# The last layer of a graph network turned round: features times weights first, then adjacency tiles as the stationary operand

## The chip, the cores and the metric

The kernel runs on one core of a Trainium2 chip. The metric is device microseconds of one execution; the median of three runs before the change is 409.58 us (409.0 to 409.75). The matrix engine is called TensorE or PE, its weight loads PEld; VectorE is DVE, ScalarE is ACT, GpSimd is POOL, and SyncE is SP, which here only starts transfers.

## The reference, cut to what matters

A graph of 2048 nodes with 256 features per node and a dense 2048 x 2048 adjacency matrix goes through two residual blocks, with a layer norm and a relu ahead of each:

```python
h = jnp.maximum(_layernorm(x, axis=-1), 0.0)
x = x + _L0_gnn_ref(h, adj, W1, W2, W3, W4, W5, W6)   # six times: z = relu(adj @ (z @ w))
h = jnp.maximum(_layernorm(x, axis=-1), 0.0)
x = x + _L1_gnn_ref(h, adj, W)

def _L1_gnn_ref(x, adj, W):
    adj_hat = adj + jnp.eye(n)
    d_inv_sqrt = adj_hat.sum(axis=1) ** (-0.5)
    adj_norm = d_inv_sqrt[:, None] * adj_hat * d_inv_sqrt[None, :]
    return relu(adj_norm @ x @ W)                     # W is 256 x 256, called W7 below
```

## The kernel before, in words

All products with the adjacency matrix are done in float16 with split operands: each float32 number is held as a high half and a low half (`at_hi` and `at_lo` for the transposed and scaled adjacency, `z_hi` and `z_lo` for the features), and each product is the sum of three matmuls, high by low, low by high and high by high (`products`, L882 to L895). Layers 3 and 4 pack both halves into one stationary tile and need two. The transposed adjacency stays in SBUF, 16 chunks of 128 nodes by 2048.

A *tile* below is one quarter of the nodes, 512 of them (`it` or `g` from 0 to 3); a *chunk* is 128 nodes (`j` from 0 to 15). A `unit` (L897) is one tile of one layer: for 16 chunks, the feature chunk (128 x 128) is the stationary operand and 512 columns of the adjacency chunk move, so a unit is 48 matmuls of 512 columns. Its sum is in one PSUM bank and comes out transposed, features by nodes. Functions can be hung into a unit ahead of a given chunk (`slots`): small products, or transposes, that belong to the tile before. Each engine carries out its own program strictly in its written order, with semaphores between engines. There is no planner.

In the first layer (L962) the products are 256 columns wide, and fp32 transposes of the next adjacency rows lie between them: four transposes after every two chunks.

Layer 6 works on the features first with adjacency and then multiplies by W6 (128 x 256). For every tile DVE scales the sum into `pT` (L735), ACT writes its high half (L394) and DVE its low half (L730) into `gT`. PE multiplies the four chunks of 128 nodes by both halves of W6: 12 matmuls of 256 columns into `work2`, PSUM banks 0 and 1 of `work` (`halves_product`, L923, called from `small_a`, L946). ACT takes the relu (L401, the tile `x6`), DVE adds it to x (L743), takes the statistics (L746, L749), POOL takes a power (L273), and DVE makes `rstd` and `nbias` (L753, L754). ACT then writes y, four relus with these as scale and bias (L406), and DVE splits it into halves (`split_y`, L757). y already has the column factor of the normalised adjacency in it.

The last layer is done in the order (A + I) y, then W7. y has 256 features, hence two units per tile, called 7 and 8 in the code (L1036 to L1048). For the identity's share y is transposed on PE with float16 identity matmuls (`y_transposed`, L999), 16 per tile. DVE adds both (`a_plus_i`, L775), ACT and DVE split the result, and PE multiplies it by W7, in two pieces of 12 matmuls of 256 columns per tile (`last_product`, L1010). The last tile's second piece is four fp32 matmuls instead (`very_last_product`, L1018). ACT takes the relu with the row factor (L415), DVE adds it to x (L795), and SP stores (L228), with two chunks of the output stored singly at the end.

The order of PE around the change: layer 6 tile 0, with the tail of layer 5 in it; layer 6 tiles 1 to 3, each with the W6 piece of the tile before at chunk 5; the last layer's first units, with the W6 piece of tile 3 at chunk 5 of the first; y transposes of tile 0 only after 12 chunks of both units; the rest in a loop.

## Time and profile before

| | us |
|---|---|
| median of three runs | 409.58 (409.0 to 409.75) |
| the profiled execution | 409.49 |
| its span | 407.3 |
| PE busy | 396.2 (97%), 2354 matmuls |
| weight loads busy | 239.9 (59%) |
| DVE busy | 167.4 (41%) |
| ACT busy | 149.1 (37%) |
| POOL busy | 22.6 (6%) |

The span is the time from the first to the last instruction in the profile; the execution's own time lies 2.19 us above it. Engines work at the same time, so their busy times do not add up. Matmuls are pipelined: the length that a matmul has in the profile (0.38 us for 512 columns) is from its start to its modelled end, while the next one starts much earlier. The pace is read from start to start. A releaser is what ended an engine's idle time.

### The profile page before, as it was taken

The numbers are of one execution on the slowest core, as the hardware profiler recorded it, in microseconds if no ns is written. First come the engines' busy times: TensorE is split into PE (matmuls) and PEld (weight loads), VectorE is DVE, ScalarE is ACT, GpSimd is POOL, SyncE is SP. The second block draws the span as 40 slices with busy tenths as digits, with TensorE's granted clock in tenths as the row PEclk, the third lists the DMA queues.
The fourth block names the chain that finished last, engine by engine and source line by source line (L and its number), as shares of the span: only waits on it lengthen the run. The fifth ranks groups of instructions, "written<-read, shape, count | busy, mean of one in ns | idle before, by whom it ended". The sixth has DMA issues, their size and how long they took to land.

```text
span 407.3 us, 6870 instructions
## 1 busy us (share of the span) xinstructions
PE 396.2 (97%) x2354; PEld 239.9 (59%) x2354; DVE 167.4 (41%) x406; ACT 149.1 (37%) x211; POOL 22.6 (6%) x46
## 2 busy tenths in 40 slices
PE   5989999999999999999999999999999999999995
PEld 5978999998544455555555444455455555455552
DVE  4859877779511113213113252116556342212323
ACT  3488999996043325233433000012332120010201
POOL 3200100000000000000000200100000000000000
PEclk9799999999999999999999999999999999999999
DMA  8907656613114555532220000000000010010101
GB/s 264 413 24 282 229 208 215 255 47 130 79 34 172 206 206 208 193 117 105 103 103 0 2 0 0 0 2 0 0 0 2 0 39 15 2 51 2 51 0 52
DMA packets 10164, 38.78 MB, mean 95 GB/s; under 512 B 928, under 2 KB 6048, under 8 KB 6048
## 3 DMA queue, kind: packets, MB, share of 16 engines
q1 hardware_dynamic: 10144, 38.51, 25.9%
q8 instruction: 14, 0.23, 0.2%
q14 instruction: 6, 0.05, 0.0%
HBM read 36.41 MB, written 2.10 MB: 95 GB/s over the span
## 4 chain that ended last, share of the span: by engine, by line
PE 89%; DVE 5%; ACT 3%; issue 1%; DMA 1%; SPq 1%; DVEq 0%; ACTq 0%
PE acc L891 27%; PE acc L895 20%; PE acc L894 20%; PE acc L893 7%; PE work L871 5%; PE acc L919 3%; DVE at_lo L538 2%; ACT z_lo L291 1%; PE acc L956 1%; DMA wts<-in_L_gnn_W 1%; PE work L939 1%; PE work L927 1%; PE work L926 1%; PE work L928 1%; PE work L816 1%
## 5 line engine op out<-in xcount | busy, mean ns | idle before, releaser
L891 PE MATMUL acc<-at_lo,z_hi 128*128 (+2 forms) x512 | 180.5, 352 | 0.5 <-DVE at_lo L538 0.4
L895 PE MATMUL acc<-at_hi,z_hi 128*128 (+2 forms) x384 | 131.9, 344 | 0.0
L894 PE MATMUL acc<-at_hi,z_lo 128*128 (+2 forms) x384 | 131.9, 344 | 0.0
L891 PEld LDWEIGHTS acc<-at_lo,z_hi 128*128 128x128 f16 x512 | 50.5, 99 | 45.3 <-issue 1.9
L895 PEld LDWEIGHTS acc<-at_hi,z_hi 128*128 128x128 f16 x384 | 37.6, 98 | 31.6
L894 PEld LDWEIGHTS acc<-at_hi,z_lo 128*128 128x128 f16 x384 | 37.5, 98 | 29.7 <-issue 0.3
L538 DVE SCALAR_TENSOR_TENSOR at_lo<-work,ascale,at_hi 128x512 f16<-128x512 f32 (+1 forms) x64 | 45.0, 744 | 9.9 <-ACT at_hi L335 9.3
L893 PE MATMUL acc<-at_hi,z_hi 128*128 (+1 forms) x128 | 48.5, 379 | 0.0
L335 ACT ACTIVATE at_hi<-work,ascale 128x512 f16<-128x512 f32 (+1 forms) x64 | 41.1, 687 | 5.7 <-PE work L871 4.1
L871 PE MATMUL work<-eye,ring 128*128 128x128 f32 x256 | 38.7, 274 | 1.3 <-DVE at_lo L538 0.9
L871 PEld LDWEIGHTS work<-eye,ring 128*128 128x128 f32 x256 | 29.5, 141 | 3.8 <-DVE at_lo L538 2.3
L366 ACT ACTIVATE ring<-ring 128x2048 f32<-128x2048 f32 x16 | 30.4, 1901 | 0.3 <-DMA ring<-in_adj 0.3
L291 ACT ACTIVATE z_lo<-ring 128x2048 f16<-128x2048 f32 x15 | 28.6, 1904 | 0.1
L359 ACT ACTIVATE z_hi<-acc,zmul (+2 forms) x12 | 7.3, 616 | 46.6 <-PE acc L919 38.4
L891 PE MATMUL acc<-at_lo,ring 128*128 128x512 f16 (+1 forms) x64 | 24.3, 379 | 0.0
L894 PE MATMUL acc<-at_hi,ring 128*128 128x512 f16 (+1 forms) x64 | 24.3, 379 | 0.0
L895 PE MATMUL acc<-at_hi,ring 128*128 128x512 f16 (+1 forms) x64 | 24.3, 379 | 0.0
L560 DVE SCALAR_TENSOR_TENSOR zT<-acc,tab 128x512 f32 (+1 forms) x8 | 5.5, 692 | 44.4 <-PE acc L895 44.4
L394 ACT ACTIVATE ring<-ring 128x512 f16<-128x512 f32 x8 | 5.0, 623 | 47.7 <-DVE ring L787 38.7
L893 PEld LDWEIGHTS acc<-at_hi,z_hi 128*128 128x128 f16 x128 | 12.5, 98 | 14.8 <-issue 1.0
L406 ACT ACTIVATE ring<-xs,nbias,rstd 128x256 f32 x16 | 8.3, 588 | 20.9 <-DVE nbias L754 20.9
L359 ACT ACTIVATE z_hi<-work,zmul 128x512 f32 x4 | 2.7, 687 | 35.4 <-PE work L944 35.4
(167 smaller groups left out, 354.5 us busy)
## 6 DMA issues: line engine op xcount, KB each, us to landing
ring<-in_adj SPq DMA_DIRECT2D x32, 1024.0 KB, 4.9
xs<-in_x SPq DMA_DIRECT2D x4, 512.0 KB, 4.7
out<-xs SPq DMA_DIRECT2D x3, 512.0 KB, 2.9
w7s<-in_L_gnn_W SPq DMA_DIRECT2D x1, 256.0 KB, 13.3
out<-xs SPq DMA_DIRECT2D x1, 256.0 KB, 2.2
out<-xs SPq DMA_DIRECT2D x2, 128.0 KB, 2.1
wts<-in_L_gnn_W SPq DMA_DIRECT2D x1, 128.0 KB, 4.5
wts<-in_L_gnn_W SPq DMA_DIRECT2D x2, 64.0 KB, 3.9
```

Of the source, the lines that this page charges most:

```text
L291: nc.scalar.activation(junk, ring[:, s, :], ACT.Abs, accum_out=rowsum[:, bass.ds(b, 1)]).then_inc(abs_done, 1)
L335: nc.scalar.activation(at_hi[:, 4 * q:4 * q + 4, bass.ds(g * IT + s * P, P)], work[:, q, :].rearrange("p (c f) -> p c f", c=4), ACT.Copy, ...
L359: nc.scalar.activation(z_hi[:, l % 2, bass.ds(it * CG, CG), 0:width], z_bank(l, it, width), ACT.Copy, scale=zmul[:, l + 1:l + 2]).then_inc ...
L366: nc.scalar.activation(again[b % 2], again[b % 2], ACT.Copy, accum_out=degree[:, b:b + 1]).then_inc(deg_row, 1)
L406: last = nc.scalar.activation(tmp[:, c, :], xs[:, k, :], ACT.Relu, scale=rstd[:, bass.ds(k, 1)], bias=nbias[:, bass.ds(k, 1)])
L538: nc.vector.scalar_tensor_tensor(out=at_lo[:, 4 * q:4 * q + 4, at], in0=work[:, q, :].rearrange("p (c f) -> p c f", c=4), scalar=ascale[:, ...
L871: last = nc.tensor.transpose(work[:, q, k * P:(k + 1) * P], ring[:, s, n:n + P], eye[:, :])
L891: nc.tensor.matmul(out_, zh, b, start=first, stop=False)
L893: return nc.tensor.matmul(out_, zh, a, start=False, stop=last)
L894: nc.tensor.matmul(out_, zl, a, start=False, stop=False)
L895: return nc.tensor.matmul(out_, zh, a, start=False, stop=last)
L919: last = nc.tensor.matmul(acc[:, bass.ds(it * IT + c * width, width)], zT[:, c * P:(c + 1) * P], w, start=True, stop=True)
```

## The change

The last layer is computed as A (y W7) + y W7. For each tile of nodes y is transposed on PE in fp32 (8 transposes, into PSUM banks 2 and 3 of `work`), ACT and DVE split the transposed y into halves (`yT_high`, `yT_low`), PE multiplies by both halves of W7 (24 matmuls of 256 columns into `work2`), and ACT and DVE split v = y W7, scaled by 2^-19, into `v_hi` and `v_lo`. Then for each of the 16 row blocks of 128 nodes the adjacency tile of 128 x 128 is the stationary operand and v's 256 columns move: 16 chunks of three matmuls each, into a PSUM bank of its own for each of four blocks (`block_products`). The sum comes out with nodes on the partitions. DVE adds the halves of v, multiplies the sum by the row's scale and adds v (`result`), ACT takes the relu, and DVE adds to x. The stores of SP are the same.

The new order on PE: y transposes of a tile lie at chunk 14 of the next unit of layer 6, the W7 piece of a tile at chunk 10 of the unit after that. Behind layer 6 the first four row blocks are done in parts, as chunks of v come ready, with the remaining small products between them; the other twelve run in a loop of three rounds, each of them in one piece. The steps of ACT and DVE on layer 6 are written out for each tile instead of in a loop on ACT, so ACT's y relus no longer take their scale and bias from a register address; those of the results do. On DVE, `yT_low` of a tile comes ahead of the next tile's `layer_6`, which evacuates the sum, and `v_lows` ahead of `yT_low`.

Lines that are taken out are left out of this cut; they are the functions named above. Also left out are the new semaphores and the changed factor in `dO`.

```diff
+x6 = z_hi[:, 0, :, :].rearrange("p c f -> p (c f)").bitcast(F32).rearrange("p (c f) -> p c f", c=CG)
 pT = ring[:, 1, 0:IT]
...
+gT = slot3[:, 6 * D:6 * D + 2 * IT].rearrange("p (s n) -> p s n", s=2)
 tmp = ring[:, 1, IT:IT + CG * D].rearrange("p (c f) -> p c f", c=CG)
...
+v32 = ring[:, 1, IT + CG * D:IT + CG * D + 2 * D].rearrange("p (c f) -> p c f", c=2)
+yT = z_lo[:, 0, :, :].rearrange("p c f -> p (c f)").rearrange("p (h s n) -> p h s n", h=2, s=2)
+v_hi = ring[:, 2, :].bitcast(F16).rearrange("p (c f) -> p c f", c=NC)
+v_lo = ring[:, 0, :].bitcast(F16).rearrange("p (c f) -> p c f", c=NC)
...
+yT_ps = work[:, 2:4, :]
...
+    def g_high(it):
+        act.wait_ge(t_ready, 4 * 5 + it + 1)
+        nc.scalar.activation(gT[:, 0, :], pT, ACT.Copy).then_inc(g_hi, 1)
+    def x6_relu(it):
+        act.wait_ge(z_mm, 4 * 6 + it + 1)
         nc.scalar.activation(x6, work2, ACT.Relu, scale=s6[:, 0:1]).then_inc(x_relu, 1)
...
+    def y_relu(it):
+        act.wait_ge(ln_ready, G + it + 1)
         for c in range(CG):
             k = it * CG + c
...
+            last = nc.scalar.activation(tmp[:, c, :], xs[:, k, :], ACT.Relu, scale=rstd[:, k:k + 1],
+                                        bias=nbias[:, k:k + 1])
+        last.then_inc(y_done, 1)
+    def yT_high(it):
+        act.wait_ge(yt_mm, it + 1)
+        nc.scalar.activation(yT[:, :, 0, :], yT_ps, ACT.Copy).then_inc(y_hi, 1)
+    def v_highs(it):
+        act.wait_ge(v_mm, it + 1)
+        nc.scalar.activation(v_hi[:, it * CG:it * CG + CG, :], work2, ACT.Copy,
+                             scale=V_SHIFT).then_inc(v_high, 1)
+    act.wait_ge(w_split, 2)
+    for it in range(G):
+        g_high(it)
+        x6_relu(it)
+        if it == G - 1:
+            v_highs(it - 1)
+        y_relu(it)
+        if 0 < it < G - 1:
+            v_highs(it - 1)
+        yT_high(it)
+    v_highs(G - 1)
+    def result_relu(g, k):
+        act.wait_ge(o_sum, g * CG + k + 1)
+        nc.scalar.activation(tmp[:, 2 + k % 2, :], tmp[:, k % 2, :], ACT.Relu,
+                             scale=dO[:, bass.ds(g * CG + k, 1)]).then_inc(o_relu, 1)
+    with act.Fori(0, G) as g:
+        for k in range(CG):
+            result_relu(g, k)
...
+    def yT_low(it):
+        dve.wait_ge(y_hi, it + 1)
+        nc.vector.tensor_tensor(yT[:, :, 1, :], yT_ps, yT[:, :, 0, :], ALU.subtract).then_inc(y_split, 1)
+    def v_lows(it):
+        dve.wait_ge(v_high, it + 1)
         c = slice(it * CG, it * CG + CG)
...
+        nc.vector.scalar_tensor_tensor(out=v_lo[:, c, :], in0=work2, scalar=V_SHIFT, in1=v_hi[:, c, :],
+                                       op0=ALU.mult, op1=ALU.subtract).then_inc(v_split, 1)
+    for it in range(G):
         layer_6(it)
...
         x1_stats(it)
...
+        if it > 0:
+            v_lows(it - 1)
+        yT_low(it)
+    v_lows(G - 1)
+    def result(g, k):
+        b = bass.ds(g * CG + k, 1)
+        nc.vector.tensor_tensor(v32[:, k % 2, :].unsqueeze(1), v_hi[:, b, :], v_lo[:, b, :],
+                                ALU.add).then_inc(v_sum, 1)
+        dve.wait_ge(v_sum, g * CG + k + 1)
+        dve.wait_ge(block_mm, g * CG + k + 1)
+        nc.vector.scalar_tensor_tensor(out=tmp[:, k % 2, :], in0=acc[:, k * IT:k * IT + D], scalar=ainv[:, b],
+                                       in1=v32[:, k % 2, :], op0=ALU.mult, op1=ALU.add).then_inc(o_sum, 1)
+        dve.wait_ge(o_relu, g * CG + k + 1)
+        nc.vector.tensor_tensor(xs[:, b, :], xs[:, b, :], tmp[:, 2 + k % 2, :].unsqueeze(1),
+                                ALU.add).then_inc(o_done, 1)
+    dve.wait_ge(v_split, G)
+    with dve.Fori(0, G) as g:
+        for k in range(CG):
+            result(g, k)
...
+    def w6_product(it):
+        pe.wait_ge(g_split, it + 1)
+        if it == 1:
+            pe.wait_ge(x_relu, 1)
+        if it >= 2:
+            pe.wait_ge(v_split, it - 1)
+        for c in range(CG):
+            at = slice(c * P, (c + 1) * P)
+            last = halves_product(work2[:, c, :], gT[:, 0, at], gT[:, 1, at], w6_halves)
+        last.then_inc(z_mm, 1)
+    def y_transposes(it):
+        pe.wait_ge(y_done, it + 1)
+        for c in range(CG):
+            for h in range(2):
+                last = nc.tensor.transpose(yT_ps[:, h, c * P:(c + 1) * P], tmp[:, c, h * P:(h + 1) * P],
+                                           eye[:, :])
+        last.then_inc(yt_mm, 1)
+    def v_product(it):
+        pe.wait_ge(y_split, it + 1)
+        pe.wait_ge(x_relu, min(it + 2, G))
+        if it == G - 1:
+            pe.wait_ge(v_split, it)
+        for c in range(CG):
+            at = slice(c * P, (c + 1) * P)
+            for h in range(2):
+                last = halves_product(work2[:, c, :], yT[:, h, 0, at], yT[:, h, 1, at], w7_halves[:, :, h],
+                                      start=h == 0, stop=h == 1)
+        last.then_inc(v_mm, 1)
+    def block_products(g, k, js):
+        for j in js:
+            out_, at = acc[:, k * IT:k * IT + D], bass.ds(g * IT + k * P, P)
+            nc.tensor.matmul(out_, at_lo[:, j, at], v_hi[:, j, :], start=j == 0, stop=False)
+            nc.tensor.matmul(out_, at_hi[:, j, at], v_lo[:, j, :], start=False, stop=False)
+            last = nc.tensor.matmul(out_, at_hi[:, j, at], v_hi[:, j, :], start=False, stop=j == NC - 1)
+        if js[-1] == NC - 1:
+            last.then_inc(block_mm, 1)
     pe.wait_ge(w_split, 2)
...
+    unit(6, bank(1), IT, {5: lambda: w6_product(0), 14: lambda: y_transposes(0)})
+    unit(6, bank(2), 2 * IT, {5: lambda: w6_product(1), 10: lambda: v_product(0),
+                              14: lambda: y_transposes(1)})
+    unit(6, bank(3), 3 * IT, {5: lambda: w6_product(2), 10: lambda: v_product(1),
+                              14: lambda: y_transposes(2)})
+    first, second, third, fourth = (range(CG * q, CG * q + CG) for q in range(G))
+    pe.wait_ge(v_split, 1)
+    block_products(0, 0, first)
+    block_products(0, 1, first)
+    w6_product(3)
+    pe.wait_ge(v_split, 2)
+    block_products(0, 0, second)
+    block_products(0, 1, second)
+    v_product(2)
+    block_products(0, 2, range(0, 2 * CG))
+    pe.wait_ge(t_ready, 4 * 6)
+    block_products(0, 3, range(0, 2 * CG))
+    y_transposes(3)
+    pe.wait_ge(v_split, 3)
+    block_products(0, 0, third)
+    block_products(0, 1, third)
+    v_product(3)
+    block_products(0, 2, third)
+    block_products(0, 3, third)
+    pe.wait_ge(v_split, 4)
+    for k in range(CG):
+        block_products(0, k, fourth)
+    with pe.Fori(1, G) as g:
+        for k in range(CG):
+            pe.wait_ge(o_sum, g * CG + (k - CG + 1))
+            block_products(g, k, range(NC))
```

## Rows read from the trace of the kernel before

**Rows 1.** The page: busy times, and the PE clock over 40 slices.

```profile
PE 396.2 (97%) x2354; PEld 239.9 (59%) x2354; DVE 167.4 (41%) x406; ACT 149.1 (37%) x211; POOL 22.6 (6%) x46
...
PEclk9799999999999999999999999999999999999999
```

**Rows 2.** The page: the chain that ended last, share of the span by engine.

```profile
PE 89%; DVE 5%; ACT 3%; issue 1%; DMA 1%; SPq 1%; DVEq 0%; ACTq 0%
```

**Rows 3.** Waits of PE: reader <- releaser: us in total, times, longest.

```profile
PE acc L1023 <- DVE zT L787: 1.0, 1, 1.0
```

**Rows 4.** Table of stretches: us, busy (instructions) by engine, clock, DMA share, GB/s.

```profile
268.00:401.00 133.00, 132.86 (x728) 68.13 (x726) 47.06 (x106) 24.05 (x43) 4.03 (x4) 1.00 0.04 13
```

**Rows 5.** Timeline of PE, layer 6, tile 1: start us, us, engine line op.

```profile
268.64 0.38 PE L891 MATMUL acc<-at_lo,z_hi 128*128 128x512 f16 x1
...
271.87 0.27 PE L926 MATMUL work<-ring 128*128 128x256 f16 x1
...
273.07 0.27 PE L928 MATMUL work<-ring 128*128 128x256 f16 x1
...
280.31 0.38 PE L891 MATMUL acc<-at_lo,z_hi 128*128 x1
```

**Rows 6.** Timeline of PE in the first layer, one period.

```profile
62.46 0.60 PE L871 MATMUL work<-eye,ring 128*128 128x128 f32 x4
...
63.55 0.60 PE L871 MATMUL work<-eye,ring 128*128 128x128 f32 x4
```

**Rows 7.** Groups by line and shape: busy us, mean ns | idle before.

```profile
L891 PEld LDWEIGHTS acc<-at_lo,z_hi 128*128 128x128 f16 x512 | 50.5, 99 | 45.3 <-issue 1.9 <-DVE at_lo L538 0.6
...
L871 PEld LDWEIGHTS work<-eye,ring 128*128 128x128 f32 x256 | 29.5, 141 | 3.8 <-DVE at_lo L538 2.3 <-DVE z_lo L489 0.8
...
L743 DVE TENSOR_TENSOR xs<-xs,ring 128x1024 f32<-128x1024 f32 x4 | 4.9, 1225 | 7.1 <-ACT ring L401 7.1
...
L578 DVE SCALAR_TENSOR_TENSOR z_lo<-work,zmul,z_hi 128x512 f16<-128x512 f32 x4 | 3.0, 751 | 7.3 <-ACT z_hi L359 7.3
```

**Rows 8.** Timeline of PE around the fp16 transposes of y, tile 0.

```profile
320.50 0.22 PE L1006 MATMUL work<-eye,z_lo 128*128 128x128 f16 x1
...
321.39 0.38 PE L891 MATMUL acc<-at_lo,z_hi 128*128 128x512 f16 x1
```

**Rows 9.** Timeline of the end, all engines.

```profile
400.48 0.38 PE L895 MATMUL acc<-at_hi,ring 128*128 x1
400.90 0.42 DVE L783 TENSOR_TENSOR zT<-acc,tab 128x256 f32<-128x256 f32 x1 [7.44 <-PE acc L895]
...
403.21 1.65 DVE L795 TENSOR_TENSOR xs<-xs,ring 128x256 f32<-128x256 f32 x4 [0.51 <-ACT ring L415]
...
404.03 1.37 SPq L228 DMA_DIRECT2D out<-xs  x3
```

**Rows 10.** Timelines of ACT and DVE, from W6 of tile 0 to y.

```profile
273.38 1.11 ACT L401 ACTIVATE ring<-work,s 128x1024 f32<-128x1024 f32 x1 [3.19 <-PE work L928]
...
274.53 1.23 DVE L743 TENSOR_TENSOR xs<-xs,ring 128x1024 f32<-128x1024 f32 x1 [3.62 <-ACT ring L401]
...
279.27 0.16 DVE L754 SCALAR_TENSOR_TENSOR nbias<-mv,rstd 128x4 f32<-128x4 f32 x1
...
279.74 2.08 ACT L406 ACTIVATE ring<-xs,nbias,rstd 128x256 f32 x4 [5.25 <-DVE nbias L754]
```

**Rows 11.** Timelines of ACT and DVE, the halves of gT for tile 1.

```profile
281.73 0.61 ACT L394 ACTIVATE ring<-ring 128x512 f16<-128x512 f32 x1
...
282.37 0.69 DVE L730 TENSOR_TENSOR ring<-ring 128x512 f16<-128x512 f32 x1 [1.17 <-ACT ring L394]
```

**Rows 12.** Timeline of PE near the start.

```profile
8.69 0.80 PE L822 MATMUL work<-z_hi,ones 128*128 128x128 f32 x2 [2.25 <-ACT z_hi L280]
```

**Rows 13.** Table of stretches near the start, as rows 4.

```profile
6.00:8.60 2.60, 0.44 (x4) 0.24 (x3) 2.40 (x16) 0.75 (x2) 1.25 (x3) 1.00 0.99 270
8.60:15.40 6.80, 6.71 (x25) 5.62 (x26) 5.56 (x26) 2.01 (x5) 2.62 (x4) 0.50 1.04 419
```

More of the change, by code:

```diff
@@ L35 @@
 TO_HALF = 2.0 ** -14
+V_SHIFT = 2.0 ** -19
 EPS = 1e-5
@@ L401, in _ @@
+            def x6_relu(it):
+                act.wait_ge(z_mm, 4 * 6 + it + 1)
                 nc.scalar.activation(x6, work2, ACT.Relu, scale=s6[:, 0:1]).then_inc(x_relu, 1)
-                act.wait_ge(ln_ready, it + (G + 1))
-                act.wait_ge(z_split, it + 4 * 6)
+            def y_relu(it):
+                act.wait_ge(ln_ready, G + it + 1)
                 for c in range(CG):
                     k = it * CG + c
-                    last = nc.scalar.activation(tmp[:, c, :], xs[:, k, :], ACT.Relu, scale=rstd[:, bass.ds(k, 1)],
-                                                bias=nbias[:, bass.ds(k, 1)])
@@ L408, in _ @@
-                last.then_inc(z_act, 1)
-            act.wait_ge(z_split, 4 * 7)
-            def result_relu(it):
-                for c in range(CG):
-                    act.wait_ge(gw_mm, it * CG + (c + 1))
-                    nc.scalar.activation(tmp[:, c, :], last4[c], ACT.Relu,
-                                         scale=dO[:, bass.ds(it * CG + c, 1)]).then_inc(o_relu, 1)
-            for h in range(2):
-                act.wait_ge(t_ready, 4 * 6 + h + 1)
-                g_high(h)
@@ L770, in _ @@
+            for it in range(G):
                 layer_6(it)
-                split_y(it - 1)
                 x1_stats(it)
-            split_y(G - 1)
-            def a_plus_i(it, h, per=2, parts=1):
-                dst, k = gsrc[h], CG // parts
-                dve.wait_ge(acc_done, it * 2 + (4 * 6 + h + 1))
-                dve.wait_ge(yt_mm, it + 1)
-                for q in range(parts):
-                    at = slice(q * IT // parts, (q + 1) * IT // parts)
-                    t = tab[:, 6, bass.ds(it * CG + q * k, k)].unsqueeze(2).to_broadcast([P, k, P])
-                    loop_step(nc.vector.tensor_tensor(
-                        dst[:, at].rearrange("p (c n) -> p c n", c=k),
-                        acc[:, h * IT + at.start:h * IT + at.stop].rearrange("p (c n) -> p c n", c=k), t, ALU.mult),
-                        it, per, h + 1)
-                    nc.vector.scalar_tensor_tensor(out=dst[:, at], in0=work[:, h, at], scalar=gmul[:, 0:1],
-                                                   in1=dst[:, at], op0=ALU.mult, op1=ALU.add).then_inc(t_ready, 1)
@@ L790, in result @@
-            def result(it):
-                for c in range(CG):
-                    dve.wait_ge(o_relu, it * CG + (c + 1))
-                    k = bass.ds(it * CG + c, 1)
-                    nc.vector.tensor_tensor(xs[:, k, :], xs[:, k, :], tmp[:, c:c + 1, :], ALU.add).then_inc(o_done, 1)
-            with dve.Fori(0, G - 1) as it:
-                for h in range(2):
-                    a_plus_i(it, h)
-                    dve.wait_ge(g_hi, it * 2 + (4 + h + 1))
-                    g_low(h)
-                result(it)
@@ L944, in small_a @@
                         last = nc.tensor.transpose(work[:, 0, c * P:(c + 1) * P], zT[:, c * P:(c + 1) * P], eye[:, :])
-                    last.then_inc(z_mm, 1)
-                elif l == 6:
-                    pe.wait_ge(g_split, it + 1)
-                    for c in range(CG):
-                        last = halves_product(work2[:, c, :], 0, c, w6_halves)
                     last.then_inc(z_mm, 1)
@@ L992, in _ @@
                         unit(l, bank(it), it * IT, slots(l, it - 1, l))
-            pe.wait_ge(w_split, 2)
-            unit(6, bank(1), IT, slots(6, 0, 6))
-            with pe.Fori(2, G) as it:
-                pe.wait_ge(x_relu, it - 1)
-                unit(6, bank(it), it * IT, slots(6, it - 1, 6))
-            def y_transposed(it):
-                for h in range(2):
-                    for c in range(CG):
-                        j = it * CG + c
-                        zh, zl = (z_hi[:, 0, j, :], z_lo[:, 0, j, :]) if h == 0 else (y1[:, 0, j, :], y1[:, 1, j, :])
-                        o = work[:, h, c * P:(c + 1) * P]
-                        nc.tensor.matmul(o, zl, eye16[:, :], start=True, stop=False)
-                        last = nc.tensor.matmul(o, zh, eye16[:, :], start=False, stop=True)
-                last.then_inc(yt_mm, 1)
```

101 lines of the change are left out of this document (13 added, 88 removed).

## The prediction

> **What bounds the kernel now.** First the busy shares: TensorE (PE) is busy for 97% of the span, and its clock stands at full speed in nearly every slice [rows 1]. Then the chain that ended last: 89% of it is PE [rows 2]. A short list of PE's waits names, in the last layer, one alone, 1.0 us [rows 3], and the table of stretches shows PE busy for 132.86 of the 133 us from 268 to 401, clock 1.00, DVE for 47 and ACT for 24 [rows 4]. So in the part that is changed a microsecond of PE work is a microsecond of time, and DVE and ACT are free unless PE comes to wait for them. I count PE's work first, its waits second, the tail third.
>
> **Two prices.** In the stretch from 268.64 (first product of layer 6, tile 1) to 280.31 (first of tile 2) lie 48 products of 512 columns and 12 of 256, the W6 piece at 271.87 [rows 5]. The pace of 256 columns: in the first layer one period from four transposes to the next four is 62.46 to 63.55, 1.09 us for six products of 256 columns and four fp32 transposes of 128 [rows 6]. All ten are spaced alike, 0.109 us (the W6 piece agrees: its 12th product starts 1.20 us after its first [rows 5]). That leaves 11.67 - 1.31 = 10.36 us for 48, 0.2158 us each. So two products of 256 cost 0.218 us where one of 512 costs 0.216.
>
> **The sum of PE's work.** Both kernels run the same code up to 268.64, so I count from there.
> Kept: 144 products of layer 6, 31.08 us; four W6 pieces of 12 x 0.109, 5.24 us.
> Last layer's adjacency products: before 384 x 0.2158 = 82.87 us; after 16 row blocks x 16 chunks x 3 = 768 x 0.1091 = 83.79 us, +0.92. Each brings its own load of 128 columns. A load takes 99 ns on the load side [rows 7], and the 16 fp16 products of 128 columns that go today from 320.50 to 321.39 [rows 8] swap weights every 0.056 us, so a load under a product of 0.109 us is hidden with room to spare. That the stationary tile is now addressed by a register (the loop over g) is the case in those 16 too.
> Transposes of y: out go 4 x 16 fp16 products (4 x 0.89 = 3.56), in come 4 x 8 fp32 transposes (32 x 0.109 = 3.49), -0.07.
> W7: before 7 pieces of 12 inside the stream, 9.17 us (the eighth is split off into the tail); after 4 x 24 x 0.109 = 10.47, +1.30.
> Together 134.07 us after. Before, the last product starts at 400.48 and its place ends at 400.70 [rows 9], 132.06 us after 268.64; my rows add up to 131.9 there, so 0.16 is loop and rounding, and I keep it. PE's own work: +2.2 us.
>
> Two rates of the Trainium skill speak louder against smaller products: "TensorE: Matmul & The Clock Gate", section "Back-to-back issue gap", gives for sustained pairs of load and product about 81 ns at 128 columns and 131 ns at 512, so on a straight line 98 ns at 256; by them the 384 products would be 50 us and the 768 about 75. The trace disagrees at both ends (0.056 and 0.216 us), and my sum does not use them.
>
> **The waits that the new order brings.** The y transposes of tile 0 now sit inside tile 1 of layer 6 at chunk 14. Today nothing on PE asks for y before layer 7 is well under way. The chain to y today: W6's last product starts at 273.07 [rows 5], ACT's relu 273.38, DVE's add 274.53, statistics, POOL's power and nbias, whose last step starts at 279.27 and takes 0.16; ACT's four relus of y start at 279.74 and take 2.08 [rows 10]. The same instructions are kept. The relus' addresses come from a register today and not after, so I start them 0.04 after nbias, at 279.47, and PE sees y at 281.60 (281.88 with today's gap). PE reaches chunk 14 after the W6 piece (ends 273.18) and nine chunks of 3 x 0.2158: 279.01. **It waits 2.6 us** (to 2.9). Everything behind it on PE's queue waits too: the transposes, chunks 14 and 15, all of tile 2.
>
> I walk on from there with the same steps: 0.31 us from the start of a last 256 product to its reader (0.42 for 512, [rows 9]), 0.04 between DVE and ACT; gT halves 0.61 and 0.69 [rows 11]; 4.90 us from the start of the add to nbias; 2.07 for y's relus; for the new wide operations ACT copy 1.11 (as the relu of 1024 columns [rows 10]), DVE subtraction 1.23 and v_lo 1.29 (0.75 for 512, plus what 1024 cost over 512: 1.225 - 0.69 [rows 7, 11]).
> Tile 2 starts at 283.8. DVE is in yT_low(0) until 285.05 and only then reads tile 1's sums (ready 283.97): off-scale, ACT half, DVE half end at 287.14, PE wants them at 287.01: wait 0.2. y(1) is there at 296.9, wanted at 296.96: none. Tile 3 starts at 299.1; again behind yT_low(1) the g halves end at 302.6, wanted 302.4: 0.3. y(2) at 312.4, wanted 312.4. From 314.6 the first blocks run, 2.6 us; W6(3) is then wanted at 317.2, but DVE does v_lo(1) and yT_low(2) first and its g half ends at 318.05: 0.9. After that y(3) (328.0, wanted 329.9) is early, yT_low(3) and v_lo(3) end within 0.1 us of their call. Sum of the waits about 4.2 us, of which 2.6 rest on rows nearly alone, and 1.6 on times that could shift by a few tenths each (0.8 to 2.4).
> Behind that, per row block (5.2 us on PE) DVE has 1.3 us and ACT 0.5: hidden. No transfer is added.
>
> **The tail.** Before: last product starts 400.48, span ends 407.3: 6.8 us, with four DVE steps of a+I, four fp32 products, four relus, four adds and the stores [rows 9]; the last add ends 404.86, 2.44 before the end. After: 0.31 to the reader, 0.48 sum of 256 columns, 0.52 relu, 0.42 add, with 0.04 at the two hand-overs, then the same 2.44: 4.25. The three steps use register addresses, which cost 0.27 more at the one place where I can read it (0.31 instead of 0.04 [rows 10]); bounds 0 to 0.8, taken 0.45: 4.7 us. The tail gains 2.1.
>
> **Sum.** 268.64 + 134.07 + 0.16 + 4.2 = 407.07; last product's start 0.11 earlier, 406.96; + 4.7 = 411.7 span. The profiled execution took 409.49 for a span of 407.3, 2.19 around it: 413.9 us. Against the profiled execution +4.4, and that one lies 0.1 under the median of 409.58. So the tail pays for PE's extra work, and the waits are the loss.
>
> **Rivals.**
> A, the clock falls at the first wait. PE stood idle once before for such a time, 2.25 us up to 8.69 [rows 12], and from 8.6 to 15.4 its granted clock was 0.50, the 1.2 GHz level [rows 13]; what it did in these 6.8 us at half speed cost 3.4. The new wait of 2.6 us is longer. For: the only row of such a length. Against: behind it PE there had small pieces and further waits, here a dense stream, so the level may return sooner, and in front of it lie 250 us of work. Price 3.4, or half of it if it lasts half as long: 415.6 to 417.3, 415.6 the nearer. The Trainium skill's page "TensorE: Matmul & The Clock Gate", section "HAM oscillation — how this bites in real kernels", states that waits between bursts put TensorE back to the half clock; the row agrees.
> B, the weight loads become the bound. Longest load in the trace: 141 ns, of fp32 tiles [rows 7]; if the register-addressed adjacency tile took that and could not be hidden, 768 x (0.141 - 0.109) = +24.6 us, 438. Against: those 141-ns loads themselves sit under a pace of 0.109 [rows 6]. The skill's two rates named above go the same way, by about as much.
> C, not slower: PE does not wait, the chain from W6 to y is 2.6 us shorter than today. It is decided at the first y transposes: W6's last product to y must take 5.9 us instead of 8.5. Then the later waits, which hang on the same chain, mostly go too: 413.9 - 4.2 = 409.7, no change; with the tail's registers free, 409.2. Against: all its instructions stand in [rows 10] with no gap but POOL's turn of 1.2 us.
>
> **Chances.** As summed 0.50; A 0.36; B 0.04; C 0.07; something else 0.03. About 0.2%, 0.8 us, is what can be told from no change. Faster by more than that 0.03, within 0.07, slower 0.90. The likeliest case alone spans 412.0 (waits 0.8 less, tail 0.45 less, pace of 256 at half that of 512, 0.9 less) to 414.8; with A the range is 411.8 to 417.2.
>
> **What would show it.** PE idle before the first fp32 transposes of y for 2.6 us, released by ACT's relu of y; shorter waits at W6 pieces 1 to 3, released by DVE; products of 256 columns 0.109 apart through the last 63 us; last product to end of span 4.7; granted clock 1.00 from 280 on (A: a stretch of 0.50 right behind the first wait). The prediction is wrong if the pace is off by 0.005 us (3.8 us in the sum), if the first wait is absent, or if the clock falls.

## The result, and the profile after

The changed kernel took 413.06 us in the median of six executions (411.91 to 414.34), the kernel before 409.09 in as many (408.5 to 409.75). The ratio is 1.0097, with a 95% interval of 1.0072 to 1.0121: slower by 1%, some 4 us. The profiled execution took 412.33 us for a span of 410.2.

The page of the changed kernel: span, busy times by engine, PE's clock over 40 slices, and the chain that ended last by engine.

```profile
span 410.2 us, 7798 instructions
...
PE 395.5 (96%) x2710; PEld 276.7 (67%) x2710; DVE 166.5 (41%) x404; ACT 154.6 (38%) x212; POOL 22.6 (6%) x46
...
PEclk9989999999999999999999999999999999999999
...
PE 86%; DVE 5%; ACT 3%; issue 3%; DMA 1%; SPq 1%; POOL 0%; DVEq 0%; POOLq 0%; ACTq 0%
```

PE has 356 more records than before and is busy for 395.5 us, about as long as the 396.2 of [rows 1], in a span that is 2.9 us longer. The chain has 86% PE where it had 89 [rows 2]. Table of stretches (us, busy and count of PE, PEld, DVE, ACT and POOL, clock, DMA share, GB/s), the same stretch as in [rows 4]:

```profile
268.00:401.00 133.00, 130.14 (x1047) 102.18 (x1046) 47.22 (x107) 30.23 (x46) 4.04 (x4) 1.00 0.04 15
```

PE stands idle there for 2.86 us, where it was 0.14. Waits of PE (in total, times, longest):

```profile
PE work L1001 <- ACT ring L417: 2.4, 1, 2.4
...
PE work L921 <- DVE ring L753: 0.4, 1, 0.4
```

The one wait of [rows 3] is gone with the old tail; these two are new. In the changed kernel L1001 is the y transposes, L417 ACT's relus of y, L424 and L776 the halves of the transposed y (yT_high, yT_low), L582 the sums of layer 6 taken out of PSUM, L753 the low half of gT, L921 to L923 the small pieces with W6 and W7, L887 to L891 the products of layer 6, and L1022 to L1024 those of the row blocks. PE's timeline shows where the first lies (start us, us, engine, line, operation, [idle before <- releaser]):

```profile
271.84 0.27 PE L921 MATMUL work<-ring 128*128 128x256 f16 x1
...
278.76 0.38 PE L891 MATMUL acc<-at_hi,z_hi 128*128 128x512 f16 x1
281.56 1.09 PE L1001 MATMUL work<-eye,ring 128*128 128x128 f32 x8 [2.42 <-ACT ring L417]
282.49 0.38 PE L887 MATMUL acc<-at_lo,z_hi 128*128 128x512 f16 x1
...
287.02 0.27 PE L921 MATMUL work<-ring 128*128 128x256 f16 x1
```

The W6 piece of tile 0 starts where it did in [rows 5], 0.03 us off. The last product ahead of the y transposes starts at 278.76, so they were due at 278.98; they start at 281.56. ACT and DVE in the same stretch, in the order of the chain:

```profile
279.43 2.07 ACT L417 ACTIVATE ring<-xs,nbias,rstd 128x256 f32<-128x256 f32 x4 [4.97 <-DVE nbias L770]
282.69 1.02 ACT L424 ACTIVATE z_lo<-work 128x1024 f16<-128x1024 f32 x1 [1.18 <-PE work L1001]
...
283.75 1.23 DVE L776 TENSOR_TENSOR z_lo<-work,z_lo 128x1024 f16<-128x1024 f32 x1 [4.35 <-ACT z_lo L424]
284.89 0.68 DVE L582 TENSOR_TENSOR ring<-acc,tab 128x512 f32<-128x512 f32 x1
286.26 0.69 DVE L753 TENSOR_TENSOR ring<-ring 128x512 f16<-128x512 f32 x1 [0.69 <-ACT ring L405]
```

ACT's relu of W6 and its four relus of y are those of [rows 10]; the latter start at 279.43, 0.03 us behind nbias where it was 0.31, and end at 281.50. DVE turns to the sums of tile 1 at 284.89, once yT_low (283.75) is through.

### The profile page after: what moved, and what is told of

Same layout as the page of the kernel before. It is cut to its first block, busy times and chain, and to the rows that moved or that the text cites. A ratio compares the mean times of both kernels' runs of the same rounds, so it can differ in the third digit from the quotient of the medians.

```text
span 410.2 us, 7798 instructions
## 1 busy us (share of the span) xinstructions
PE 395.5 (96%) x2710; PEld 276.7 (67%) x2710; DVE 166.5 (41%) x404; ACT 154.6 (38%) x212; POOL 22.6 (6%) x46
## 4 chain that ended last, share of the span: by engine, by line
PE 86%; DVE 5%; ACT 3%; issue 3%; DMA 1%; SPq 1%; POOL 0%; DVEq 0%; POOLq 0%; ACTq 0%
PE acc L887 19%; PE acc L891 12%; PE acc L890 12%; PE acc L889 7%; PE acc L1023 7%; PE acc L1024 7%; PE acc L1022 7%; PE work L872 6%; PE acc L915 3%; PE work L921 1%; PE work L923 1%; PE work L922 1%; DMA xs<-in_x 1%; ACT z_lo L301 1%; DVE at_lo L558 1%
## 5 line engine op out<-in xcount | busy, mean ns | idle before, releaser
L887 PE MATMUL acc<-at_lo,z_hi 128*128 (+2 forms) x448 | 156.2, 349 | 0.4 <-DVE at_lo L558 0.4
L891 PE MATMUL acc<-at_hi,z_hi 128*128 (+2 forms) x320 | 107.7, 336 | 0.0
L890 PE MATMUL acc<-at_hi,z_lo 128*128 (+2 forms) x320 | 107.7, 336 | 0.0
L1023 PE MATMUL acc<-ring,at_hi 128*128 128x256 f16 x256 | 69.8, 273 | 0.0
L1022 PE MATMUL acc<-ring,at_lo 128*128 128x256 f16 x256 | 69.8, 273 | 0.0
L1024 PE MATMUL acc<-ring,at_hi 128*128 128x256 f16 x256 | 69.8, 273 | 0.0
L887 PEld LDWEIGHTS acc<-at_lo,z_hi 128*128 128x128 f16 x448 | 44.3, 99 | 37.5 <-issue 1.6
L891 PEld LDWEIGHTS acc<-at_hi,z_hi 128*128 128x128 f16 x320 | 31.3, 98 | 24.0
L447 ACT ACTIVATE ring<-ring,dO 128x256 f32<-128x256 f32 x16 | 8.1, 508 | 62.9 <-DVE ring L800 62.9
L1023 PEld LDWEIGHTS acc<-ring,at_hi 128*128 (+1 forms) x256 | 25.0, 98 | 3.1
L1022 PEld LDWEIGHTS acc<-ring,at_lo 128*128 (+1 forms) x256 | 25.0, 98 | 3.0
L1024 PEld LDWEIGHTS acc<-ring,at_hi 128*128 (+1 forms) x256 | 25.0, 98 | 2.9
```

The costliest lines, as they stand in the source:

```text
L887: nc.tensor.matmul(out_, zh, b, start=first, stop=False)
L890: nc.tensor.matmul(out_, zl, a, start=False, stop=False)
L891: return nc.tensor.matmul(out_, zh, a, start=False, stop=last)
L1022: nc.tensor.matmul(out_, at_lo[:, j, at], v_hi[:, j, :], start=j == 0, stop=False)
L1023: nc.tensor.matmul(out_, at_hi[:, j, at], v_lo[:, j, :], start=False, stop=False)
L1024: last = nc.tensor.matmul(out_, at_hi[:, j, at], v_hi[:, j, :], start=False, stop=j == NC - 1)
```

## Experiments

**The changed kernel again.** Nothing is changed; the question is the spread of its times.

> The changed kernel itself, once more. Six executions so far gave 411.91 to 414.34 us; three of them at a mean granted clock of 0.996 lie at 411.9 to 412.4, three at 0.987 to 0.992 at 413.7 to 414.3. Theory (the clock sometimes falls at the first y wait of 2.4 us): again two groups, about 1.5 to 2 us apart, and the slower one with a lower mean clock than the faster. Rival (the clock differs only in the start of the kernel, where nothing is bound by PE, and the spread is something else): time and mean clock not ordered alike.

Measured: 413.22 us (411.69 to 414.19), ratio 1.0099 (1.0075 to 1.0123). Time and mean granted clock of all twelve executions of this kernel:

```
411.69 1.000   411.87 0.996   411.91 0.996   412.33 0.996   412.44 0.996
412.98 0.991   413.45 0.992   413.68 0.991   413.94 0.992   413.95 0.992   414.19 0.987   414.34 0.987
```

Five lie at 411.7 to 412.4, seven at 413.0 to 414.3, and the mean clock splits them in the same way. That alone names no place for the loss: a mean clock of 0.992 stands at times of the kernel before too, whose profile has its half clock near the start [rows 13]. So the traces have to show it. The profiled execution of this round was one of the seven. Its table of stretches:

```profile
268.00:279.00 11.00, 10.59 (x55) 5.18 (x53) 4.89 (x14) 1.87 (x3) 1.01 (x1) 1.00 0.01 1
...
282.00:284.00 2.00, 2.00 (x7) 0.73 (x6) 0.81 (x1) 1.02 (x1) 0.00 (x0) 0.52 0.00 0
284.00:286.00 2.00, 2.00 (x8) 0.71 (x7) 1.14 (x3) 0.63 (x1) 0.00 (x0) 0.63 0.00 0
286.00:288.00 2.00, 2.00 (x11) 0.94 (x10) 0.66 (x1) 0.00 (x0) 0.00 (x0) 1.00 0.00 0
```

and PE's timeline from the y transposes to the next W6 piece:

```profile
281.00 1.09 PE L1001 MATMUL work<-eye,ring 128*128 128x128 f32 x8 [2.42 <-ACT ring L417]
...
282.20 0.63 PE L890 MATMUL acc<-at_hi,z_lo 128*128 128x512 f16 x1
282.62 0.63 PE L891 MATMUL acc<-at_hi,z_hi 128*128 128x512 f16 x1
...
288.15 0.27 PE L921 MATMUL work<-ring 128*128 128x256 f16 x1
```

The granted clock is 0.52 and 0.63 of full from 282 to 286, from the end of the transposes on: products of 512 columns stand 0.42 us apart (282.20, 282.62), the pace of the 1.2 GHz level; from 286 on the clock is at 1.00 again, so it was down for some 3.4 us (0.48 of 2 us and 0.37 of 2 are missing, 1.7 us of full speed). From the transposes' start to the next W6 piece it takes 288.15 - 281.00 = 7.15 us; in the first profile, undisturbed here (clock 1.00 from 268 on), it took 287.02 - 281.56 = 5.46. So **a fall costs 1.7 us**. Full clock ahead of the wait, 1.00 from 268 to 279. Nothing else parts the two profiles behind the transposes: from the next W6 piece to the end of the span they take 123.18 us (410.2 - 287.02) and 123.15 (411.3 - 288.15), and ahead of the transposes it is the first, without the fall, that is 0.56 us later. How many executions had the fall can only be inferred, since two were profiled. Without a fall the kernel should stay below some 413.0: the reordered kernel further down, which has no such wait, reaches 409.74, and the waits are 3.26 us. Six of the twelve lie clearly above that, and 412.98 is at the edge: **six or seven of twelve**.

**The wait filled.** PE works through it:

```diff
+            def filled(it):
+                for _ in range(11):
+                    nc.tensor.matmul(work[:, 3, :], at_hi[:, 0, 0:P], at_hi[:, 0, 0:IT], start=True, stop=True)
+                y_transposes(it)
-            unit(6, bank(1), IT, {5: lambda: w6_product(0), 14: lambda: y_transposes(0)})
+            unit(6, bank(1), IT, {5: lambda: w6_product(0), 14: lambda: filled(0)})
```

> The changed kernel with 11 idle products of 512 columns (11 x 0.2158 = 2.4 us, into a PSUM bank that is free then) written ahead of the first y transposes, whose result is not used. PE now works through the time in which it waited for y(0). Theory (clock): PE's work grows by no more than the wait was long, so the span stays at the 410.2 of the undisturbed executions, and the slower group is gone: all executions at 412.0 to 412.6. Rival (the spread has nothing to do with the wait): the same two groups as without the filling, up to 414.3.

Measured: 412.31 us (411.36 to 412.8), ratio 1.0078 (1.0060 to 1.0097). The timeline:

```profile
278.91 2.54 PE L1031 MATMUL work<-at_hi 128*128 128x512 f16 x11
281.49 1.09 PE L1001 MATMUL work<-eye,ring 128*128 128x128 f32 x8
282.42 0.38 PE L887 MATMUL acc<-at_lo,z_hi 128*128 128x512 f16 x1
```

The eleven products take the place of the wait, the transposes start 2.58 us after the idle products did, as before, the granted clock is 1.00 from 268 on, and no execution is above 412.8. 0.9 us less than the 413.22 beside it is what six or seven falls in twelve at 1.7 us come to (0.85 to 1.0). The two intervals overlap (1.0060 to 1.0097 against 1.0075 to 1.0123), so the gain by itself is weak evidence; it agrees with the price read from the two traces, and the rival (a spread that has nothing to do with the wait) does not explain why the upper times are gone. What is left of the spread, 1.4 us, is no more than the kernel before has (408.19 to 409.9, measured beside it), or the reordered kernel without the wait (407.74 to 409.74); in both the slower executions tend to have the lower mean clock.

**A longer wait.** ACT does the relus of y(0) twice:

```diff
                 act.wait_ge(ln_ready, G + it + 1)
+                if it == 0:
+                    for c in range(CG):
+                        nc.scalar.activation(ring[:, 2, c * D:(c + 1) * D], xs[:, c, :], ACT.Relu,
+                                             scale=rstd[:, c:c + 1], bias=nbias[:, c:c + 1])
```

> The changed kernel with ACT's four relus of y(0) done once more into a free place ahead of the real ones, 2.07 us. Theory (PE waits for y(0) and hands every microsecond on; a longer idle time always brings the clock down): wait 4.5 us instead of 2.4, the clock at 0.50 in a stretch right behind it in the profiled execution too, and 2.07 us for the wait plus 1.7 (half of 3.4) to 3.4 for the clock against the undisturbed 412.3: 416.1 to 417.8. If the clock does not fall: 414.4. If the wait were not on the path at all: 412.3.

Measured: 416.01 us (415.5 to 416.32) in four executions, ratio 1.0177 (1.0157 to 1.0197). The timeline:

```profile
283.18 1.97 PE L1005 MATMUL work<-eye,ring 128*128 128x128 f32 x8 [4.38 <-ACT ring L421]
284.94 0.63 PE L891 MATMUL acc<-at_lo,z_hi 128*128 128x512 f16 x1
...
290.18 0.27 PE L925 MATMUL work<-ring 128*128 128x256 f16 x1
```

PE waits 4.4 us. The clock is down already when the transposes start (first adjacency product 1.76 us later, where it was 0.93), and the stretch to the next W6 piece takes 290.18 - 283.18 = 7.00 us, 1.54 more than undisturbed. All four executions lie together. As an estimate, 413.22 + 2.07 + (1.54 - 1.0 already in that median) = 415.8: every microsecond of this chain is a microsecond of the kernel. The lower end of what I expected was 0.1 us too high, the upper end 1.8: the clock came back sooner than near the start of the kernel (0.50 from 283 to 286 and 0.82 in the next microsecond, some 3.4 us in all, of which the first 0.2 still lay in the wait and cost nothing).

**The same work, another order.** PE, ACT and DVE change places as follows:

```diff
 # PE
-            unit(6, bank(1), IT, {5: lambda: w6_product(0), 14: lambda: y_transposes(0)})
-            unit(6, bank(2), 2 * IT, {5: lambda: w6_product(1), 10: lambda: v_product(0),
-                                      14: lambda: y_transposes(1)})
+            unit(6, bank(1), IT, {5: lambda: w6_product(0)})
+            unit(6, bank(2), 2 * IT, {3: lambda: y_transposes(0), 5: lambda: w6_product(1), 10: lambda: v_product(0)})
 # tile 3 likewise with y_transposes(1) at chunk 3
             block_products(0, 1, first)
+            y_transposes(2)
             w6_product(3)
 # ACT
                 g_high(it)
+                if it > 0:
+                    yT_high(it - 1)
                 x6_relu(it)
 ...
-                yT_high(it)
+            yT_high(G - 1)
 # DVE
                 layer_6(it)
+                if it > 0:
+                    yT_low(it - 1)
                 x1_stats(it)
                 if it > 0:
                     v_lows(it - 1)
-                yT_low(it)
+            yT_low(G - 1)
```

> The changed kernel with the same work in another order: y transposes of tiles 0 and 1 at chunk 3 of the next unit but one instead of chunk 14 of the next, those of tile 2 behind the first blocks; on ACT the high half of gT, on DVE layer_6 (sums out of PSUM) ahead of yT_high and yT_low of the tile before. Theory (the waits of 2.6 and 0.6 us are only the order's, and with them the clock's fall goes too): no wait over 0.1 us in layers 6 and 7, last product 3.2 us earlier, span 407.0, 409.2 us in every execution, so the same as the kernel before. Rival (the chain from W6 to y is too long for any place): the time moves by under 1 us and the wait turns up at the new place.

Measured: 408.93 us (407.74 to 409.74) in twelve executions, ratio 1.0005 (0.9992 to 1.0018) to the kernel before at 408.74. Table of stretches, then PE and DVE around tile 0's y:

```profile
268.00:401.00 133.00, 133.00 (x1079) 105.81 (x1078) 48.53 (x110) 30.61 (x47) 4.03 (x4) 1.00 0.05 16
```

```profile
281.65 1.04 PE L1005 MATMUL work<-eye,ring 128*128 128x128 f32 x8
...
283.82 0.27 PE L925 MATMUL work<-ring 128*128 128x256 f16 x1
...
279.91 0.69 DVE L584 TENSOR_TENSOR ring<-acc,tab 128x512 f32<-128x512 f32 x1 [1.08 <-PE acc L895]
281.50 0.69 DVE L755 TENSOR_TENSOR ring<-ring 128x512 f16<-128x512 f32 x1 [0.89 <-ACT ring L405]
283.78 1.22 DVE L778 TENSOR_TENSOR z_lo<-work,z_lo 128x1024 f16<-128x1024 f32 x1 [1.59 <-ACT z_lo L424]
```

PE is busy for all of the 133.00 us. DVE reads the sums of tile 1 at 279.91, ahead of yT_low (283.78), and its half of gT (281.50) is long there when W6's piece is due at 283.82. The last product starts at 402.07, and since the y relus start 0.56 us earlier here (278.87 against 279.43), that is 3.26 us less than 405.89: the waits, all of them. The whole loss of the change was its order, and in the better order it gains nothing either: the ratio's interval has 1 inside. Which of the three moves (PE, ACT, DVE) is needed is settled for PE alone by the next run; the orders of ACT and DVE were not changed without PE's.

**Only the place on PE.**

```diff
-            unit(6, bank(1), IT, {5: lambda: w6_product(0), 14: lambda: y_transposes(0)})
-            unit(6, bank(2), 2 * IT, {5: lambda: w6_product(1), 10: lambda: v_product(0),
+            unit(6, bank(1), IT, {5: lambda: w6_product(0)})
+            unit(6, bank(2), 2 * IT, {3: lambda: y_transposes(0), 5: lambda: w6_product(1), 10: lambda: v_product(0),
                                       14: lambda: y_transposes(1)})
```

> The changed kernel with only the y transposes of tile 0 moved, from chunk 14 of layer 6 tile 1 to chunk 3 of tile 2 (3.2 us later on PE, past the moment at which y(0) is ready); the orders on ACT and DVE stay. Theory (the place on PE alone is not the fault, DVE's order hands the delay on: yT_low(0) stands ahead of layer_6(1) there): no wait at the transposes, but the W6 piece of tile 1 waits 3.1 us for gT, so 0.5 us slower than the changed kernel in undisturbed executions, 412.8, and up to 414.5 where the clock falls at that wait. Rival (the place on PE is all): the wait of 2.6 us goes, 409.7.

Measured: 413.96 us (411.85 to 414.92) in four executions, ratio 1.0106 (1.0077 to 1.0135). PE and DVE:

```profile
282.19 1.04 PE L1001 MATMUL work<-eye,ring 128*128 128x128 f32 x8
...
287.58 0.40 PE L921 MATMUL work<-ring 128*128 128x256 f16 x1 [3.07 <-DVE ring L753]
...
290.12 0.63 PE L887 MATMUL acc<-at_lo,z_hi 128*128 128x512 f16 x1
...
284.31 1.22 DVE L776 TENSOR_TENSOR z_lo<-work,z_lo 128x1024 f16<-128x1024 f32 x1 [4.94 <-ACT z_lo L424]
285.46 0.68 DVE L582 TENSOR_TENSOR ring<-acc,tab 128x512 f32<-128x512 f32 x1
286.83 0.69 DVE L753 TENSOR_TENSOR ring<-ring 128x512 f16<-128x512 f32 x1 [0.70 <-ACT ring L405]
```

The transposes start at 282.19 without a wait, and the wait turns up at the next piece, 3.07 us at 287.58, because DVE takes yT_low (284.31) ahead of tile 1's sums (285.46) and gT (286.83). The clock falls there in the profiled execution: 12 products of 256 columns take 290.12 - 287.58 = 2.54 us instead of 1.31. Moving the consumer alone moves the wait.

**Columns.** The kernel before with products of 256 columns in tiles 1 to 3 of the last layer:

```diff
+            def half_unit(l, out_, i, slots={}):
+                for s in range(2):
+                    for j in range(NC):
+                        ... (the functions hung in, at the same places)
+                        done = products(l, out_[:, s * IT // 2:(s + 1) * IT // 2], j, i + s * IT // 2,
+                                        first=j == 0, last=j == NC - 1, n=IT // 2)
+                done.then_inc(acc_done, 1)
...
-            with pe.Fori(2, G) as it:
-                unit(7, bank(0), it * IT, {6: lambda: last_product(it - 1, 1)})
+            for it in range(2, G):
+                half_unit(7, bank(0), it * IT, {6: lambda: last_product(it - 1, 1)})
... (units 8 likewise, and both units of tile 1)
```

> The kernel before with 256 moving columns instead of 512 in tiles 1 to 3 of the last layer: 288 products become 576, each with its weight load, everything else as before (PE's last loop is written out, since the addresses would need more registers than there are). Theory (a product of 256 costs 0.1092 us, two of them 0.0026 more than one of 512, and loads are hidden): 288 x 0.0026 = +0.7 us, 409.4. Rival (the loads show, 0.03 us or more on each product): over +17 us.

Measured: 409.76 us (408.71 to 410.77) in twelve executions against 409.27, ratio 1.0018 (1.0006 to 1.0030): +0.5 us in the medians, 0.2 to 1.2 by the interval, to the 0.7 expected. PE's last loop is written out here, which is inside that number. Its timeline, one product out of each period of three:

```profile
325.93 0.27 PE L894 MATMUL acc<-at_hi,z_lo 128*128 128x256 f16 x1
...
326.58 0.27 PE L894 MATMUL acc<-at_hi,z_lo 128*128 128x256 f16 x1
```

0.65 us for six (325.93 to 326.58), 0.109 each. The loads are hidden, and the price of the narrower product in three of the layer's four tiles is about that half microsecond.

**Another ending.** On the reordered kernel; dO is positive, so x + relu(s) dO = max(x, x + s dO). ACT's relu goes, and besides, DVE's last round is written out, with constant addresses (not in this cut):

```diff
+                nc.vector.scalar_tensor_tensor(out=v32[:, k % 2, :].unsqueeze(1), in0=v32[:, k % 2, :].unsqueeze(1),
+                                               scalar=dO[:, b], in1=xs[:, b, :], op0=ALU.mult,
+                                               op1=ALU.add).then_inc(v_pre, 1)
+                dve.wait_ge(v_pre, g * CG + k + 1)
                 dve.wait_ge(block_mm, g * CG + k + 1)
-                nc.vector.scalar_tensor_tensor(out=tmp[:, k % 2, :], in0=acc[:, k * IT:k * IT + D], scalar=ainv[:, b],
+                nc.vector.scalar_tensor_tensor(out=tmp[:, k % 2, :], in0=acc[:, k * IT:k * IT + D], scalar=aO[:, b],
                                                in1=v32[:, k % 2, :], op0=ALU.mult, op1=ALU.add).then_inc(o_sum, 1)
-                dve.wait_ge(o_relu, g * CG + k + 1)
-                nc.vector.tensor_tensor(xs[:, b, :], xs[:, b, :], tmp[:, 2 + k % 2, :].unsqueeze(1),
-                                        ALU.add).then_inc(o_done, 1)
+                dve.wait_ge(o_sum, g * CG + k + 1)
+                nc.vector.tensor_tensor(xs[:, b, :], xs[:, b, :], tmp[:, k % 2, :].unsqueeze(1),
+                                        ALU.max).then_inc(o_done, 1)
```

> The reordered kernel with another ending of each row block: DVE forms v' = v dO + x ahead of the block's sum and then x = max(x, acc a' + v') with a' = ainv dO, the same value since dO is positive; ACT's relu is gone, and the last round's addresses are constants. Theory (the tail is a chain of hand-overs, 4.3 us from the last product to the end): 0.31 + 0.48 + 0.04 + 0.42 + 2.1 = 3.4 us, so 0.9 less: span 405.4, time 408.0, against 408.9 for the reordered one. DVE's work per block grows from 1.3 to 1.8 us, under PE's 5.2. Rival (the last store's landing is what counts, and starts no earlier): within 0.2 us of the reordered one.

Measured: 408.01 us (407.17 to 408.6) in nine executions, ratio 0.9972 (0.9961 to 0.9983). Its end:

```profile
402.36 0.27 PE L1026 MATMUL acc<-ring,at_hi 128*128 128x256 f16 x1
402.74 0.48 DVE L800 SCALAR_TENSOR_TENSOR ring<-acc,aO,ring 128x256 f32<-128x256 f32 x1 [3.44 <-PE acc L1026]
403.26 0.42 DVE L803 TENSOR_TENSOR xs<-xs,ring 128x256 f32<-128x256 f32 x1
```

Last product to end of span: 405.8 - 402.36 = 3.4 us, as expected, where the changed kernel has 4.3. Of the 0.9 some 0.7 is ACT's relu with its hand-overs (0.13 + 0.51 + 0.13, less the 0.04 from DVE to DVE that is left), and 0.1 goes with the constant address: DVE starts 0.38 us after the last product instead of 0.48. Faster than both kernels.

**The last block in halves.** On top of that, the last row block's products, steps and store are done for 128 columns at a time, the second half into another bank; PE's last round too has constant addresses now (this cut shows PE's part alone):

```diff
+            for h in range(2):
+                out_ = acc[:, 3 * IT:3 * IT + P] if h == 0 else work[:, 2, 0:P]
+                c = slice(h * P, h * P + P)
+                for j in range(NC):
+                    nc.tensor.matmul(out_, at_lo[:, j, at], v_hi[:, j, c], start=j == 0, stop=False)
+                    ...
+                last.then_inc(block_mm, 1)
```

> The kernel with the max ending, and its last row block done in two halves of 128 columns, each with its own bank, last steps and store of 64 KB. PE's last 5.24 us become 96 x 0.0556 = 5.34, the two DVE steps of 128 columns take about 0.34 and 0.28 instead of 0.48 and 0.42, the store may land 0.1 sooner. Theory: 0.3 us less than the max ending alone, 407.7, so 1.0 us (0.25%) under the kernel before. Rival (halves pay more in products than they save behind them): 408.0 or above.

Measured: 407.16 us (406.64 to 407.69) in six executions, **ratio 0.9952 (0.9938 to 0.9966)**, 2.1 us under the kernel before beside it. Its last product and last DVE step:

```profile
402.47 0.22 PE L1089 MATMUL work<-ring,at_hi 128*128 128x128 f16 x1
...
403.11 0.29 DVE L828 TENSOR_TENSOR xs<-xs,ring 128x128 f32<-128x128 f32 x1
```

From the last product it is 2.8 us to the end at 405.3, 0.6 less than with the whole block, and the last DVE step takes 0.29 instead of 0.42. I had counted 0.3: the median is 0.85 lower than the other's, of which the profile explains 0.5 to 0.6 (its six executions all have a mean clock of 0.996, the nine of the other run from 0.992 to 1.0). How much of the rest is the draw of executions is left open.

## Why the prediction came out as it did, point by point

I said 413.9 in a range of 411.8 to 417.2, with 0.9 for slower; the first six executions give 413.06. That closeness is in part luck: two steps were too dear by 1.4 us together, about 1 us of clock that the sum did not have came in on the other side, and what I took as the likeliest case, a clock that does not fall, is the case of five or six executions in twelve. By my own last sentence the prediction as summed is wrong where the clock falls, so it is wrong for the others. The ends of the range did not follow from their terms either: the three deductions give 411.75, not 412.0. The main steps, in their order:

**PE's own work, 134.07 us and 0.16 for loops: right.** From 268.61 to the end of the last product's place (405.89 + 0.11) lie 137.39 us; without the waits of 3.2 that is 134.2. The pace in the last layer is 0.32 to 0.33 us for three products (405.57 to 405.89 in the rows of the end below), 0.109 each, as in [rows 6]. Loads by register address take what the others take [rows 7], and here are the new wide steps with them (busy us, mean ns | idle before):

```profile
L1022 PEld LDWEIGHTS acc<-ring,at_lo 128*128 x192 | 18.8, 98 | 2.1
...
L776 DVE TENSOR_TENSOR z_lo<-work,z_lo 128x1024 f16<-128x1024 f32 x4 | 4.9, 1225 | 9.4 <-ACT z_lo L424 9.2
...
L424 ACT ACTIVATE z_lo<-work 128x1024 f16<-128x1024 f32 x4 | 4.1, 1024 | 4.9 <-PE work L1001 4.9
```

So the rival of the loads (B) is gone, with the experiment on columns behind it. The 141 ns that I called the longest load of the trace was not: with other fp32 tiles loads of some 192 ns stand there, and single ones of 333. It changes nothing, as the adjacency tiles' loads take 98. The two rates of the Trainium skill that I set against the trace ("TensorE: Matmul & The Clock Gate", section "Back-to-back issue gap", 81 ns at 128 columns and 131 at 512) do not hold in this kernel: 0.109 us at 256 and 0.056 at 128 were measured in it and its variants.

**The first wait, 2.6 us: right**, with place and releaser. 2.58 us (278.98 to 281.56), the 0.04 of a constant address included.

**The waits behind it, 1.6 us: the term that was mis-sized.** Measured: none at the W6 pieces of tiles 1 and 2 (0.2 and 0.3 foreseen), 0.6 at that of tile 3 (0.9; the table's 0.4 counts from the modelled end of the product before, 0.27 us after its start), none at the end (0.1). I had priced ACT's copies of 1024 elements at 1.11 us, like its relu of as many into fp32, and v_lo at 1.29; they take 1.02, 1.01 and 1.23. A tenth here and there decides whether PE, due at 287.01, finds its operand at 287.14 or just in time: it was there at 286.95, and PE began at 287.02. The whole of the waits is 3.2 instead of 4.2. The reordered kernel shows that this is all they are: without them its last product comes 3.26 us earlier.

**The tail, 4.7 us: 0.4 too dear.** End of the changed kernel:

```profile
405.57 0.27 PE L1024 MATMUL acc<-ring,at_hi 128*128 128x256 f16 x1
...
405.89 0.27 PE L1024 MATMUL acc<-ring,at_hi 128*128 128x256 f16 x1
...
406.37 0.48 DVE L800 SCALAR_TENSOR_TENSOR ring<-acc,ainv,ring 128x256 f32<-128x256 f32 x1 [3.23 <-PE acc L1024]
406.98 0.51 ACT L447 ACTIVATE ring<-ring,dO 128x256 f32<-128x256 f32 x1 [4.73 <-DVE ring L800]
407.62 0.42 DVE L803 TENSOR_TENSOR xs<-xs,ring 128x256 f32 x1 [0.76 <-ACT ring L447]
408.07 0.34 SPq L238 DMA_DIRECT2D out<-xs  x1
```

From 405.89 to 410.2 it is 4.3 us against the 6.8 of [rows 9]. The three hand-overs take 0.17, 0.09 and 0.09 more than I had without registers (0.48, 0.13 and 0.13, against 0.31, 0.04 and 0.04), 0.35 where I took 0.45. Of the 0.17 only 0.09 is the register address: in the kernel with the max ending DVE starts 0.47 us after a block's last product where its address is in a register (381.40 to 381.87) and 0.38 where it is a constant (402.36 to 402.74). Where the rest of it comes from is open: my 0.31 is ACT's distance behind PE [rows 5, 10], not DVE's. What is left of the tail's difference is the store: it ends 2.16 us after the last add, not 2.44. The likely reason is that no other store is under way ahead of it, as one was before; no run tests that.

**The sum of the profiled execution:** 134.2 - 132.06 = +2.2 of PE's work, +3.2 of waits, -2.5 of tail: +2.9, and the spans are 410.2 and 407.3.

**Rival A, the clock falls at the first wait: it holds in half of the executions, and I had it at 0.36.** It comes in six or seven of twelve, at the lower of my two prices, 1.7 us; about 1.0 us of the median's distance is its share. The step that failed is the choice between A and its absence, as if every execution had to do the same. I had one row of such a length [rows 12, 13] and counted a long dense stream ahead of the wait against a fall; the trace of the second profile shows full clock over the 11 us ahead of the wait and half clock behind it. That the clock is back after 3.4 us and not 6.8 [rows 13] was foreseen.

The Trainium skill says of this, in "TensorE: Matmul & The Clock Gate", section "HAM oscillation — how this bites in real kernels", that for products with few rows, whose PE waits for transfers between bursts, one way out is to restructure the loop so that PE does not wait. The reordered kernel agrees in its way: without the wait it takes 4.3 us less than the changed kernel beside it, 3.3 of them the waits themselves and the other 1.0 about what the falls cost in the median.

**Rival C, not slower, did not come**, since PE did wait. Its sum without the waits, 409.7, is near what the reordered kernel takes, 408.93, level with the kernel before; 0.4 of the 0.8 between them is the tail that I had too dear.

## What to carry to other kernels

Turning a product round changed hardly anything in the matrix engine's work here, where the columns only went from 512 to 256; what it changes is when each small step is wanted, so walk the chain from producer to the new place of the consumer before choosing that place, and move the orders of the helping engines with it, or the wait only moves. An idle stretch of 2.4 us on TensorE can cost 1.7 more for the clock. And where PE is full to the last product, the cheap gains are behind it: a max in place of relu and add, constant addresses in the last round and a last piece of half the width took the ratio to the kernel before from 1.0005, in the reordered version, to 0.9952.

## What the runs showed of the hardware that I had not expected

- A wait of 2.4 us of an engine at full clock (1.00 in every stretch from 16 to 282 us of the second profile, PE busy for 249 of the 252 us from 16 to 268) took the granted clock to 0.50 for 3.4 us, and in the first profile of the same program it did not. By their times, six or seven of twelve executions had the fall. 4.4 us of waiting in a variant cost no more, 1.5 us. With the same wait filled by idle products none of six executions was above 412.8.
- The length of a wait alone does not decide. In the first profile PE also waited 2.1 us up to 27.42, for a split of VectorE, and its granted clock was 0.50 from 28 to 30 and 0.65 from 30 to 32 (the 8 in the page's row of the clock); in the kernel with the last block in halves a wait of 1.7 us up to 26.87 did the same (0.54 and 0.61), while in the reordered one 2.3 us up to 27.30 did not (1.00 from 20 to 100).
- A register address on the instruction behind a wait costs 0.09 us: on ACT and DVE between each other (0.13 against 0.04), and on DVE behind PE (0.47 against 0.38). On ACT's y relus, with two such operands and inside a loop, it was 0.28 with the loop (0.31 - 0.03); these two were not taken apart.
- ACT copies 1024 elements from PSUM to fp16 in 1.00 to 1.02 us, where its relu with a scale into fp32 takes 1.11.
